# Query projections as pairs of 64-channel products, with the sum, bias and bound on GpSimd

## What was changed

The order of a duo with a projection job becomes `"SRPPPPPPRRSWRR"` in place of `"sRJRRSWRR"`: each `P` is a pair of matmuls over 64 channels, one on each row half of the array, and each half adds up in a bank of its own. ScalarE copies both banks (128x1024) into the whole of `proj`, without bias or Relu. GpSimd's `split_halves` adds the two halves, adds the bias, bounds at zero, and then splits into high and low parts. As `proj` now holds one projection, ScalarE waits on `s_qsum`, the sum of the projection before, ahead of each copy. The turnings and dense jobs keep their form; so do the projections of the start, and the job duos. The order of GpSimd's steps is as before.

```diff
@@ -274,9 +277,10 @@
 
 
 
-        ORDERS = {(0, False): "SSRWRR", (1, False): "SRSRRWRR", (1, True): "sRJRRSWRR"}
+        ORDERS = {(0, None): "SSRWRR", (1, None): "SRSRRWRR", (1, "turn"): "sRJRRSWRR",
+                  (1, "dense"): "sRJRRSWRR", (1, "project"): "SRPPPPPPRRSWRR"}
         assert TILES // 8 * 8 == TILES and LEAD % 8 == 0
-        assert all(ORDERS[0, False].count("R") + ORDERS[1, j].count("R") == len(OCTET) for j in (False, True))
+        assert all(ORDERS[0, None].count("R") + o.count("R") == len(OCTET) for (p, _), o in ORDERS.items() if p)
 
         def is_difference(n):
             return OCTET[n % 8][2] == "difference"
@@ -290,12 +294,12 @@
 
         def maxima_of(d):
 
-            n = LEAD + d // 2 * 8 + d % 2 * ORDERS[0, False].count("R")
-            return range(n, n + ORDERS[d % 2, False].count("R"))
+            n = LEAD + d // 2 * 8 + d % 2 * ORDERS[0, None].count("R")
+            return range(n, n + ORDERS[d % 2, None].count("R"))
 
         def order_of(d, job):
 
-            return ORDERS[d % 2, job is not None]
+            return ORDERS[d % 2, job and job[0]]
 
         def reductions(n):
 
@@ -355,7 +359,7 @@
                     if what in "Ss":
                         at["scores", next(units)] = tile % 2
                         tile += 1
-                    elif what == "J":
+                    elif what in "JP" and "job" not in at:
                         at["job"] = tile % 2
                         tile += 1
                 for n in maxima_of(d):
@@ -706,6 +710,34 @@
+            def job_pair(b, hh, kind, k, oc, to, pair, first):
+
+                nb = b + hh
+                sides = [(side, slice(side * SIDE, (side + 1) * SIDE), side * BANK) for side in (first, 1 - first)]
+                if kind == "project":
+                    if pair == 0:
+                        pe.wait_ge(s_xs, nb * NA + k + 1)
+                        tile(b, to, s_qr, 4, oc * 2 + k + 1, hh)
+                    ic, term = pair // 3, pair % 3
+                    weights, columns = ((wq_high, xnT_high), (wq_high, xnT_low), (wq_low, xnT_high))[term]
+                    for side, rows, at in sides:
+                        mm = pe.matmul(score_ps[to][:, at:at + BANK], weights[rows, ic, oc * P:(oc + 1) * P],
+                                       columns[rows, k, ic, :], start=(pair == 0), stop=(pair == 5))
+                    if pair == 5:
+                        mm.then_inc(s_q, 1)
...
@@ -798,12 +830,12 @@
                 some = ahead or (now and hh == 0)
                 for d, at in enumerate(plan(hh, some, ROWS_DUO)):
                     job = duo_job(hh, some, d)
-                    units, maxs = iter((2 * d, 2 * d + 1)), iter(maxima_of(d))
+                    units, maxs, pairs = iter((2 * d, 2 * d + 1)), iter(maxima_of(d)), itertools.count()
                     for k, what in enumerate(order_of(d, job)):
+
+                        group = (LEAD + d // 2 * 8) // 8 // NST % 2
                         if what in "Ss":
                             u = next(units)
-
-                            group = (LEAD + d // 2 * 8) // 8 // NST % 2
                             if att:
                                 scores(b, hh, att, u, at["scores", u], (what == "S") ^ group)
                         elif what == "R":
@@ -881,6 +915,25 @@
+
+            def take_halves(b, hh, kind, k, oc, src):
+                nb = b + hh
+                if kind == "project":
+                    if oc == 0:
+                        act.wait_ge(s_xs, (nb + 1) * NA)
+                    else:
+                        wait(act, s_rows[1], b * ROWS)
+                    wait(act, s_qsum, (nb - 1) * 4 + oc * 2 + k)
+                    act.wait_ge(s_q, nb * 4 + oc * 2 + k + 1)
+                    to, done = proj, s_qr
+                else:
+                    if k == 0:
+                        act.wait_ge(s_badd, nb * 4)
+                    else:
+                        act.wait_ge(s_dsum, (nb - 1) * 4 + k)
+                    act.wait_ge(s_f, nb * 4 + k + 1)
+                    to, done = dense, s_dense
+                nc.scalar.activation(to[:, :, :].rearrange("p k s -> p (k s)"), score_ps[src][:, :], ACT.Copy).then_inc(done, 1)
@@ -932,7 +985,7 @@
                 some = ahead or (now and hh == 0)
                 for d, at in enumerate(plan(hh, some, ROWS_DUO)):
                     job = duo_job(hh, some, d)
-                    units = iter((2 * d, 2 * d + 1))
+                    units, taken_yet = iter((2 * d, 2 * d + 1)), False
                     for what in order_of(d, job):
                         if what in "Ss":
                             u = next(units)
@@ -1212,6 +1268,25 @@
+            def split_halves(nb, oc, a):
+
+                n = nb * 4 + oc * 2 + a
+                if a == 0:
+                    for g in range(2):
+                        wait(pool, s_load[1 - oc][g], (nb + oc) * LOADS)
+                whole, high = parts[:, 1, a * BANK:(a + 1) * BANK], slice(a * BANK, (a + 1) * BANK)
+                pool.wait_ge(s_qr, n + 1)
+                tt(whole, proj[:, 0, :], proj[:, 1, :], ALU.add).then_inc(s_qsum, 1)
+                pool.wait_ge(s_qsum, n - 3)
+                tt(whole, whole, bq_sb[:, oc:oc + 1].broadcast_to([P, BANK]), ALU.add).then_inc(s_qbias, 1)
+                pool.wait_ge(s_qbias, 2 * n - 7)
+                tt(C_SPARE, C_ONE, C_ONE, ALU.mult)
+                nc.gpsimd.tensor_scalar(whole, whole, 0.0, None, ALU.max).then_inc(s_qbias, 1)
+                pool.wait_ge(s_qbias, 2 * n - 6)
+                tt(parts_r[:, 0, high], whole, ones_row512, ALU.mult).then_inc(s_qc, 1)
+                pool.wait_ge(s_qc, n + 1)
+                tt(parts_r[:, 1, high], whole, parts[:, 0, high], ALU.subtract).then_inc(s_split, 1)
+
@@ -1301,14 +1376,14 @@
                     finish(*last)
                 if now and hh == 0:
                     for a in range(NA):
-                        split_queries(b, 1, a)
+                        split_halves(b, 1, a)
                 if prep:
                     root(b)
                     for a in range(NA):
                         normalise(b, a)
                 if ahead:
                     for a in range(NA):
-                        split_queries(b + 1, 0, a)
+                        split_halves(b + 1, 0, a)
 
             run(pool, half_step)
 
```

More of the change, by code:

```diff
@@ L123, in attention_block @@
         varp = sb("varp", [P, NA, J], FP32)
-        const = sb("const", [P, 5], FP32)
+        const = sb("const", [P, 6], FP32)
         bq_sb = sb("bq_sb", [P, 2], FP32)
         bk_sb = sb("bk_sb", [P, 2], FP32)
-        C_EPS, C_MHALF, C_3HALF, C_MONE, C_ONE = (const[:, i:i + 1] for i in range(5))
+        C_EPS, C_MHALF, C_3HALF, C_MONE, C_ONE, C_SPARE = (const[:, i:i + 1] for i in range(6))
         ones_row = vones[0:1, 0, 0:HALF, :, 1]
@@ L196, in attention_block @@
         s_split = sem("s_split")
+        s_qsum = sem("s_qsum")
+        s_qbias = sem("s_qbias")
+        s_dsum = sem("s_dsum")
         s_load = [[sem(f"s_load{i}{g}") for g in range(2)] for i in range(2)]
@@ L706, in do_job @@
                     mm.then_inc(s_f, 1)
+            def job_pair(b, hh, kind, k, oc, to, pair, first):
[13 more added lines that the diff above has]
+                else:
+                    if pair == 0:
+                        pe.wait_ge(s_xs, nb * NA + k // 2 + 1)
+                        tile(b, to, s_dense, 4, k + 1, hh)
+                    j, ic = pair // 2, pair % 2
+                    tokens = slice((k % 2 * 2 + j) * P, (k % 2 * 2 + j + 1) * P)
+                    for part, term in enumerate((xnT_high, xnT_low)):
+                        for side, rows, at in sides:
+                            mm = pe.matmul(score_ps[to][:, at + j * H:at + (j + 1) * H], term[rows, k // 2, ic, tokens],
+                                           wf_sb[rows, ic, :], start=(ic == 0 and part == 0), stop=(ic == 1 and part == 1))
+                    if pair == 3:
+                        mm.then_inc(s_f, 1)
             def project_keys(n):
@@ L815, in half_step @@
                             do_job(b, hh, *job, at["job"])
+                        elif what == "P":
+                            job_pair(b, hh, *job, at["job"], next(pairs), 1 ^ group)
                         elif last if d < 2 else att:
@@ L942, in half_step @@
                             take_job(b, hh, *job, at["job"])
+                        elif what == "P" and not taken_yet:
+                            take_halves(b, hh, *job, at["job"])
+                            taken_yet = True
                     for n in maxima_of(d):
@@ L1270, in _ @@
             nc.gpsimd.memset(kstack_f[:, PAIRS:, :], 1.0).then_inc(s_ones, 1)
-            for i, value in enumerate((EPS, -0.5, 1.5, -1.0, 1.0)):
+            for i, value in enumerate((EPS, -0.5, 1.5, -1.0, 1.0, 0.0)):
                 ins = nc.gpsimd.memset(const[:, i:i + 1], value)
```

## The computation

```
x  = queries
xn = layernorm(x)
q  = relu(xn @ Wq.T + bq); k = relu(keys @ Wk.T + bk); v = relu(values @ Wv.T + bv)
score = q.k / 4 per head;  attn = softmax(score);  a = attn @ v     (16 heads)
a  = transpose(a, (0, 1, 3, 2)).reshape(...)                        (attention + xn)
w  = where(weights >= 0, 1, -1)
y  = clip((xn @ w.T) * scale + bias, -100, 100)                     (dense part)
out = x + (a + xn) + y
```

## Baseline

| what | value |
|---|---|
| median of 3 runs | 2780.27 us (2779.51 to 2780.49) |
| the profiled execution, own time | 2782.57 us |
| its span | 2780.8 us |
| PE busy | 2742.6 us, 99% |
| ACT busy | 2448.6 us, 88% |
| DVE busy | 2333.2 us, 84% |
| POOL busy | 935.6 us, 34% |
| chain that ended last | PE 93%, ACT 4%, DVE 2%, issue 1% |

### Its profile

One profiled execution on the slowest core, in us unless ns is written; L12 is line 12 of the kernel. 1 busy time (PEld: TensorE's weight loads), 2 busy tenths in 40 slices (PEclk: granted clock), 3 DMA queues, 4 the chain that ended last, 5 costly groups with the idle time before them and its releaser, 6 DMA issues.

```text
span 2780.8 us, 61160 instructions
## 1 busy us (share of the span) xinstructions
PE 2742.6 (99%) x17860; PEld 1167.2 (42%) x17860; DVE 2333.2 (84%) x4583; ACT 2448.6 (88%) x2949; POOL 935.6 (34%) x843
## 2 busy tenths in 40 slices
PE   8999999999999999999999999999999999999997
PEld 5444444444444444444444444444444444444332
DVE  7788888888888988888888888988888888888861
ACT  4788989999898998989989898988989989889897
POOL 5314333332443314333232343314333233343100
PEclk8699999999999999999999999999999999999999
DMA  8111121221212121221121211121211222211111
GB/s 156 51 41 57 65 72 30 70 65 56 66 64 62 39 71 56 66 66 36 64 68 59 66 60 57 48 67 60 67 61 39 66 62 64 68 42 60 49 48 39
DMA packets 78365, 167.16 MB, mean 60 GB/s; under 512 B 28275, under 2 KB 32374, under 8 KB 76054
## 3 DMA queue, kind: packets, MB, share of 16 engines
q1 hardware_dynamic: 78102, 163.60, 19.4%
HBM read 36.18 MB, written 17.79 MB: 19 GB/s over the span
## 4 chain that ended last, share of the span: by engine, by line
PE 93%; ACT 4%; DVE 2%; issue 1%; DMA 0%; SPq 0%; POOL 0%; ACTq 0%; DVEq 0%; POOLq 0%
PE value_ps L636 35%; PE ring L658 33%; PE score_ps L622 17%; ACT probs L832 3%; PE score_ps L687 1%; PE score_ps L702 1%; PE score_ps L679 1%; PE score_ps L691 1%; PE score_ps L689 1%; PE score_ps L704 1%; DVE probs L961 1%; PE ring L713 0%; PE ring L667 0%; ACT excess L848 0%; DMA probs<-keys_t 0%
## 5 line engine op out<-in xcount | busy, mean ns | idle before, releaser
L832 ACT ACTIVATE probs<-score_ps 128x1024 f32<-128x1024 f32 x2048 | 1998.8, 1024 | 228.3 <-PE score_ps L622 218.9
L986 DVE TENSOR_REDUCE mx<-ring 128x1 f32<-128x512 f32 x2952 | 1877.5, 685 | 346.0 <-PE ring L658 341.0
L658 PE MATMUL ring<-kstack,qstack 48*128 48x512 f32 x3444 | 1169.6, 467 | 2.1 <-DVE mx L961 0.6
L636 PE MATMUL value_ps<-probs,vones 128*32 128x512 f32 x8192 | 1092.5, 605 | 1.2 <-ACT taken L839 0.4
L622 PE MATMUL score_ps<-qstack,kstack 51*128 51x512 f32 x4096 | 778.3, 409 | 6.5 <-ACT probs L832 4.5
L658 PEld LDWEIGHTS ring<-kstack,qstack 48*128 48x128 f32 x3444 | 499.2, 184 | 622.9 <-DVE mx L986 414.7
L622 PEld LDWEIGHTS score_ps<-qstack,kstack 51*128 51x128 f32 x4096 | 390.5, 186 | 109.9 <-ACT probs L832 53.1
L1144 POOL TENSOR_TENSOR dense<-dense,affine 128x512 f32<-128x512 f32 x128 | 163.8, 1280 | 745.6 <-ACT dense L882 741.8
L961 DVE CUSTOM_DVE_ANT_0 excess<-ring,excess 128x512 f32<-128x512 f32 x512 | 349.0, 682 | 8.6 <-ACT excess L901 8.6
L636 PEld LDWEIGHTS value_ps<-probs,vones 128*32 128x32 f32 x8192 | 161.5, 108 | 330.5 <-issue 298.0
L848 ACT ACTIVATE excess<-ring 128x512 f32<-128x512 f32 x492 | 294.0, 597 | 1.7 <-PE ring L658 1.5
(11 more groups left out here) (96 smaller groups left out, 1383.1 us busy)
## 6 DMA issues: line engine op xcount, KB each, us to landing
qstack<-parts SPq DMA_DIRECT2D x768, 64.0 KB, 2.5
fin<-taken SPq DMA_DIRECT2D x256, 128.0 KB, 2.9
xin<-x SPq DMA_DIRECT2D x16, 1024.0 KB, 4.9
base_cur<-base_new SPq DMA_DIRECT2D x16, 1024.0 KB, 5.4
fin<-recip SPq DMA_DIRECT2D x31, 512.0 KB
out<-fin SPq DMA_DIRECT2D x31, 512.0 KB, 2.6
qstack<-proj SPq DMA_DIRECT2D x256, 12.0 KB
kstack<-base_cur SPq DMA_DIRECT2D x16, 128.0 KB, 6.2
```

Of the source, the lines that this page charges most:

```text
L636: mm = pe.matmul(value_ps[h4 * 32:(h4 + 1) * 32, :], vones[:, 2 * tp + c, hh * HALF + side * PAIRS + 2 * g + j, :, :], probs[:, q % 2 * GR ...
L658: pe.matmul(ps[:, :], qstack[nh][rows, pair, st * P:(st + 1) * P], keys, start=True, stop=True).then_inc(s_mm, 1)
L832: nc.scalar.activation(probs[:, q % 2 * GROUP + u % GROUP, :], score_ps[src][:, :], ACT.Exp, scale=EXP_SCALE).then_inc(s_probs, 1)
L986: nc.vector.tensor_reduce(most, src[:, :], AX.X, ALU.max).then_inc(s_mx, 1)
```

## Forecast, written ahead of the run

The prediction took TensorE, busy 99% of the span, to bound the steady loop. From 2780 us it took 10 for the pairs, added 217 for the wait and 84 for the clock: 3071, forecast as 3070 us, between 2985 and 3130.

## On the chip

The kernel now needs 9.3% more time.

The changed kernel takes 3039.19 us (median of 6 runs, 3037.24 to 3044.37) against 2780.68 us before: a ratio of 1.0932, with a 95% interval of 1.0918 to 1.0946. That is 258.5 us more.

What follows compares the result with a forecast made beforehand.

Steps and rivals of the forecast that it cites:

- step from the timeline of before: Second half step: ScalarE's second projection copy waits for GpSimd's sum behind finish, delaying TensorE's scores; 15.5 us, 14 times, 217 us.
- pairs' gain: Projection jobs in the loop: only changes between full and half arrays go, 0.1 to 0.2 us a job, about 10 us.
- term of the clock: Behind each of 14 stalls TensorE runs 12 us at half speed, costing 6 us each, 84 us more.
- strongest other way: First projection's sum made before ScalarE asks for the second: only the pairs' gain left, 2770 us; chance of faster 0.03.

## Afterwards

### Why the prediction was right, and which of its terms were off

**The cause.** The change is slower because of one wait. `proj` used to have a slot for each token half; now it holds one projection in two halves, so ScalarE may copy the second projection only after GpSimd has summed the first. In the second half step GpSimd makes that sum behind `finish`, which waits for reciprocals on their way through DRAM. ScalarE stood still 14 times, 15 us each, 210.3 us in all, and TensorE, which needed the tile that ScalarE held, 14 times, 194.5 us in all. With the splits moved ahead of `finish` and all else of the change kept, the kernel took 2794.3 us, not 3039.2. With such a wait alone added to the kernel before, it took 3043.0 us. The first shows that the wait is needed for 245 of the 258.5 us, the second that it is enough for a loss of that size. The Trainium skill, in PSUM — Partial Sum Buffer, section Engine vs sequencer instructions, calls the queues of ScalarE and GpSimd strict FIFO; the trace agrees, as the sum, whose input was there at 873.2 us, ran at 891.3 us behind a `finish` with which it shares no data, and ScalarE's exponentials waited behind its copy.

**The step from the timeline of before was right.** The prediction laid ScalarE's second copy (at 808.19 us) beside the end of `finish` in GpSimd's order (822.6 us) and forecast a release of the tile at 824.9 and 15.5 us lost a time, 14 times, 217 us. (824.9 less the 810.08 at which the scores had started is 14.8, not the 14.9 that it states; the forecast does not hang on it.) Measured with matmuls that hold the clock up during the wait, the two stretches around a standstill grew by 14.5 us; adding the 0.5 us that the pairs save in them gives 15.0 us, or 210 us.

**The pairs' gain was right in size.** The forecast was about 10 us for the 60 jobs. With the splits ahead of `finish`, so that no standstill hides it, the stretches that hold projections became 0.16, 0.34 and 0.33 us shorter in a batch, 0.83 us together, 12 us in 15 batches. The timeline puts the saving at the changes between full and half arrays: six pairs follow each other every 0.23 us like the six full matmuls did, but a pair fits in with the half-array row maxima around it. In the timeline the first pair starts 0.08 us behind the row maximum before it, where the first full matmul started 0.32 us behind.

**The term of the clock was mis-sized.** The prediction took 12 us at half speed behind each stop, costing 6 us, 84 us in all. That the clock would drop was right: granted 1.00 at 880 us, it was 0.50 (1.2 GHz) from 882 us to 902 us. But TensorE was back at work only 8.2 us at that level, not 12, and that cost less than half of the 6 us. With matmuls that kept TensorE busy during the wait, 12 of 14 standstills showed no low clock behind them and 2.4 us less loss each, 34 us in 14 (39 us, if only the stretch behind the release is counted). The 12 us were chosen below the 17 us of the start of the kernel before, from 104 to 121 us, where other work surrounds the return of the clock. The Trainium skill, in TensorE: Matmul & The Clock Gate, section The HAM clock gate, says that an idle array goes to 1.2 GHz and a busy one back to 2.4; here both levels and both steps show, 0.76 in the window from 881 us and 1.00 from 902 us.

**One term was missing.** On entering the loop TensorE stood still once for 17.7 us, and with the low clock behind it this stretch grew by 21.3 us. The prediction put nothing for it. The cause is the padding that aligns TensorE's loop: the trace shows 255 instructions that do nothing, one every 0.07 us, up to the loop's first matmul, where the kernel before has 23. The 24 instructions that the pairs add to the two projections ahead of the loop took the padding from 23 past zero to 255. Without the alignment that standstill and 21.2 us were gone (2773.2 against 2794.3 us, both with the splits ahead of `finish`). So it is a side effect of the changed program's length, and not of the pairs' arithmetic.

A second kind of stop came up in the kernel with 59 added matmuls in TensorE's loop: each of the 13 branches back to the start held TensorE for 3.4 to 4.0 us, not 0.4, with one instruction packet of 16 KB in each. The Trainium skill, in Runtime: NRT & Kernel Launch, section Instruction fetch mechanics, says that a taken branch to an instruction outside the part at hand stops the engine until a DMA has brought it, and that trace agrees. The 17.7 us at the entry are not of this kind: no instruction packet moved between 192.6 and 209.2 us.

**The sum.** Some 17.5 us for standstill and clock, 14 times, is 245 us; the pairs give back 12; the entry adds 21 and the last half steps 2: 256 us, where the profiled spans differ by 255.6 us. Of the forecast 290 us the clock term was 45 to 50 us too large and the wait 7 to 11 us; the missing entry made up for 21 us. The side and the mechanism were right, but the total came out as near as it did because the errors partly cancelled, and that part is luck. The strongest other way, in which the sum is made before ScalarE asks for it, was run: it took 2794.3 us with the entry standstill and 2773.2 us without, near the 2770 us that had been given for it.

### What to carry to other kernels

When a buffer loses a slot, look up in the timeline when its reader finishes in its own engine's program order, not how long it works: here GpSimd was 34% busy, and the reader stood behind an operation that waits for a DMA. Multiply such a wait by the times that it occurs, and count the low clock behind it from a stretch of the same loop. When an idle time says "issue" and sits at a loop's entry or return, list what the engine's sequencer does in it by source line, and look for instruction packets in the DMA view, before blaming the arithmetic of the change: here the one stop was padding and the others were branches.

### What the runs showed that was not expected

- With stops of 1.8 to 2.5 us behind the added matmuls the clock went to 0.50 in 11 of 14 cases, for 3.4 to 13.7 us, and the stretch behind grew by 1.0 to 5.1 us; with stops of 0.5 to 1.0 us it was 2 of 14. A short stop in a steady loop can thus cost more than its length.
- Adding matmuls to a time in which TensorE had nothing to do made the kernel 40 us slower (3079.1 against 3039.2 us), since each return to the loop's start now lost 2.4 to 7.6 us; with seven matmuls fewer the returns lost nothing.
- The padding that aligns TensorE's loop left TensorE idle for 0.55 us in the kernel before, and cost the changed kernel, whose code ahead of the loop is 24 instructions longer, 21 us. That is more than the pairs of the change gain in the whole run.
